# Reordering side work on ScalarE and VectorE in steps 4 to 10 of a token mixer, and a new wait on VectorE

## The chip, the cores and the metric

The kernel runs on one core of a Trainium2 chip. The metric is the device time of one execution in microseconds (us), as the median of several runs. The engines are called PE (TensorE), DVE (VectorE), ACT (ScalarE), POOL (GpSimd) and SP (SyncE, which issues the DMAs here).

## The reference

Input x is 2 batches of 1024 rows of 512. The reference is a block of two halves, each with a modulated layer norm in front and a gated residual behind it:

```
sa, ca, ga, sb, cb, gb = (silu(c) @ wmod) split in six
h = layernorm(x) * (1 + ca) + sa
x = x + ga * mixer(h)
h = layernorm(x) * (1 + cb) + sb
x = x + gb * ffn(h)
```

The mixer adds to each row a matrix product of the row half a sequence away (`roll(x) @ Wts.T * g + x * (1 - g)`), normalizes the sum, takes keys and values of 64 columns, forms `exp(-exp(tf) * sigmoid(k)) * v`, scans it along the sequence (`s = s * w + wkv`) and projects the states back to 512 columns. The ffn has a shared expert of 1408 columns and 32 routed experts of 352 columns, 4 for each token, with room for 64 rows in each. Everything is float32.

## The kernel before

Rows are tiled by 128: 16 tiles, 8 in each batch. Float32 products that need the precision are made as three products of a high and a low part (`wtsH`/`wtsL`, `hT`, `wguH`/`wguL`, `xsH`/`xsL`). There is no scheduler: each engine has a list of instructions written out by hand, and semaphores alone tie the lists together. An engine that meets a wait stops, with all that stands behind it in its list.

The mixer is a software pipeline of 22 steps, `for t in range(STEPS)` on each engine. The change lies in steps 5 to 9 of it. In step t:

- PE transposes the normalized rows of tile t+1 (turn "h"), multiplies tile t with the shift weights (`mixer`, L1642), projects the states of tile t-5 (`project`, L1664), transposes the mixed rows of tile t-1 ("xn") and the output rows of tile t-6 ("h2"). In steps 4, 8, 12, 16 the keys and values of four tiles follow (`keys_values`, L1655). From step 9 on there are router products (L1675), from step 10 on pieces of the shared expert (L1692, L1704).
- ACT copies the transposes out of PSUM (`take`: `hT` L743, `xnT` L748, `h2T` L758), normalizes the mixed rows (`norm_mixed`, L774 and L776) and the output rows (`norm_out`, L782 and L793). Its side work is `next_rows` (L768, the normalized rows of the second batch, `xhat`, 8 in steps 5 to 10) and `split_first` (L841 and L844, the high parts of the shared expert's first weights, steps 4 to 6). In step 5 it also copies a table of vectors, `rowT` (L736), out of PSUM.
- DVE takes the low part of the transposed rows (`h_lo`, L1064), adds the product to the mixed rows and takes their mean and variance (`mix_front`, L1156 to L1164), does the same for the residual of tile t-5 (`residual_sum`, L1169 to L1177), scales the output rows of tile t-7 (`scale_rows`, L1184), and makes the low parts of the first weights (`first_lo`, steps 6 to 8, L1198 and L1202). In step 7 `scale_weights` (L1070) makes the second batch's `wtsL`. In steps 4, 8, ... `kv_scan` (L1189, L1192) follows. `next_shift` is two small operations that `next_rows` needs.
- POOL raises the two variances of the step to the power -1/2 (`mixed_rstd` L605, `out_rstd` L612), then makes the mixed rows of tile t+1 (`mix_rows`, L629 and L633), then scales the residual and adds the shift to the output rows of tile t-7 (`scale_sum` L648, `h2_rows` L640).

The chain that goes round a tile is short hops between the engines. DVE's `mix_front` waits for POOL's `mix_rows`. The next product into the same PSUM bank waits for `mix_front`. ACT's `norm_mixed` and `norm_out` wait for POOL's powers, and these wait for DVE's variances. ACT's `hT` of the next step stands behind `norm_out` and behind whatever side work comes after it, and DVE's next step begins with `h_lo`, which waits for `hT`.

Of the kernel before, what the change touches and what calls it, by code (L numbers as in the profile page):

```python
# [59 lines left out]
def build(nc, x, Wk, Wv, Wo, Wts, gate, time_decay, time_first, ln_w, ln_b,  # L60
# [7 lines left out]
    BT = T // P  # L68
# [24 lines left out]
    with ExitStack() as ctx:  # L93
# [18 lines left out]
        NC0 = PARTS[0]  # L112
# [186 lines left out]
        ROWS = [[HB, 0, HB + 1, 1, HB + 2, HB + 3, 2, 3], [FIRST[k] for k in (0, 1, 4, 2, 5, 3, 6, 7)]]  # L299
# [16 lines left out]
        FFN_FROM = 10  # L316
# [42 lines left out]
        for q, t in enumerate(TURNS):  # L359
            k = T_BANKS[q % 3] if q < LATE_TURN else T_BANKS[(q - LATE_TURN) % 2]  # L360
# [93 lines left out]
        with nc.Block() as block:  # L454
# [263 lines left out]
            def _(act):  # L718
# [43 lines left out]
                def next_rows(i):  # L762

                    act.wait_ge(nb_ok, 1 if i >= HB else 2)
                    s = xslot(1, i)
                    act.wait_ge(mix_ok, s + 1)
                    turn_full(act, ("h", FIRST.index(s)))
                    a.activation(xhat[:, s, :], xres[:, BT + i, :], ACT.Identity, scale=rs[:, i:i + 1], bias=nb[:, i:i + 1]).then_inc(xrow_ok, 1)  # L768

                def norm_mixed(t):  # L770
                    r, at = mx[:, t % 3, :], slice(t % 2, t % 2 + 1)
                    act.wait_ge(rsx_ok, t + 1)
                    act.wait_ge(vex_ok, 2 * t + 2)
                    a.activation(nbx[:, at], negx[:, at], ACT.Copy, scale=rsx[:, at]).then_inc(nbx_ok, 1)  # L774
                    act.wait_ge(nbx_ok, t + 1)
                    a.activation(r, r, ACT.Identity, scale=rsx[:, at], bias=nbx[:, at]).then_inc(xn_ok, 1)  # L776
# [60 lines left out]
                def split_first(f):  # L837
                    if f == 0:
                        act.wait_ge(w_in, 48)
                    if f < NC0:  # L840
                        a.activation(wguH[f][:, :, :, :], wgu0[:, :, :, f * P:(f + 1) * P], ACT.Copy).then_inc(whi_ok, 1)  # L841
                        return
                    for q in range(NC0):
                        ins = a.activation(wdH[q][:, :], wd0[:, q, :], ACT.Copy)  # L844
                    ins.then_inc(whi_ok, 1)
# [102 lines left out]
                for t in range(STEPS):  # L948
                    g, s = divmod(t - FFN_FROM, GT)
                    for q in before_mixer(t):  # L950
                        take(q)
                    if t == BT - 1:
                        scale_weights(1)
                    if g >= 0 and s in (1, 2):
                        prod_hi(0, g, s - 1)
                    if g >= 0 and s < 2:
                        gate_only(0, g, s)
                    for q in amid(t) if t == 0 else []:
                        take(q)
                    if t < GT:  # L960
                        part_out(t + 3)
                    for q in ahead_of_outs(t) + (amid(t) if t else []):
                        take(q)
                    if t == 0:
                        turn_taken(act, ("kv",))
                        for c in range(C):
                            a.activation(kvW[:, c, :], kvT[:, c, :], ACT.Copy, scale=cols[:, LNW + c:LNW + c + 1]).then_inc(kvW_ok, 1)
                    if t == 4:
                        act.wait_ge(kvb_ok, 1)
                    if t in SPLIT_FIRST:  # L970
                        split_group(0, g + 1)

                    for k in {7: (2,), 8: (4,), 9: (6,), 10: (7,)}.get(t, ()):
                        next_rows(ROWS[1][k])
                    if t < NT:
                        norm_mixed(t)
                    if t in ROUTER_FIRST:
                        logits_out(router_group(t))
                    if 0 <= t - 5 < NT:
                        norm_out(t - 5)  # L980
                    if g >= 0 and s == 2:
                        exps(g)
                    if 4 <= t < 4 + NC0 + 1:
                        split_first(t - 4)

                    for k in {5: (0,), 6: (1,), 7: (3,), 8: (5,)}.get(t, ()):
                        next_rows(ROWS[1][k])
                    if scan_group(t) is not None:
                        decay_factor(scan_group(t))
                    for q in late(t):  # L990
                        take(q)
                    if router_group(t) is not None:
                        if t not in ROUTER_FIRST:
                            logits_out(router_group(t))
                        sigma_exp(router_group(t))
                        if t not in SPLIT_FIRST:
                            split_group(0, g + 1)
# [31 lines left out]
            def _(dve):  # L1029
# [24 lines left out]
                def next_shift(h):  # L1054

                    at = slice(h * HB, (h + 1) * HB)
                    link(v.tensor_tensor(neg1[:, at], mv1[:, at, 0], neg_one[:, at], ALU.mult))
                    dve.wait_ge(rsf_ok, 8 - h)
                    v.tensor_tensor(nb[:, at], neg1[:, at], rs[:, at], ALU.mult).then_inc(nb_ok, 1)
# [7 lines left out]
                def scale_weights(b):  # L1067
                    for c in range(C):
                        dve.wait_ge(wts_hi, b * C + c + 1)
                        v.scalar_tensor_tensor(wtsL[:, c, :], wtsT[:, c, :], dcol[:, b, K_1CA, c:c + 1],  # L1070
                                               wtsH[:, c, :].bitcast(F32), ALU.mult, ALU.subtract).then_inc(wts_lo, 1)
# [338 lines left out]
                for t in range(STEPS):  # L1410
                    g, s = divmod(t - FFN_FROM, GT)
                    if 1 < t + 1 < NT:
                        h_lo(t + 1)
                    if g > 0 and s == 0:
                        down(0, g - 1, 2)
                        down(0, g - 1, 3)
                    if g >= 0 and s == 0:
                        sigma_of(g)
                        shifted_logits(g)
                    if g >= 0 and s in (1, 2):  # L1420
                        gate_up(0, g, s - 1)
                    if t == 5:
                        next_shift(1)
                    if t == 7:
                        next_shift(0)
                    if t == 0:
                        dve.wait_ge(bias_full, 1)
                        link(v.tensor_scalar(kvbias[:, 0:1], modb[0:S, KVB_AT:KVB_AT + 1], 0.5, None, ALU.mult))
                        v.tensor_copy(kvbias[:, 1:2], modb[0:S, KVB_AT + 1:KVB_AT + 2]).then_inc(kvb_ok, 1)
                    if t == BT - 1:  # L1430
                        scale_weights(1)
                    if t == 17:
                        lo_group(0, g + 1)
                    if t < NT:
                        mix_front(t)
                    if 0 <= t - 5 < NT:
                        residual_sum(t - 5)
                    if t == 0:
                        for i in (2, 3):
                            first_stats(0, i)  # L1440
                        first_var(5)
                        for i in (2, 3):
                            first_rows(i)
                    if t >= 7:
                        scale_rows(t - 7)
                    if g >= 0 and s == 3:
                        top_experts(g)
                    if 6 <= t < 6 + NC0 + 1:
                        first_lo(t - 6)
                    if t == 4:  # L1450
                        gates()
                    for q in {2: FIRST[0:3], 3: FIRST[3:6], 5: FIRST[6:8]}.get(t, ()):
                        first_stats(1, q)
                    if t == 3:
                        first_var(6)
                    if t == 5:
                        first_var(7)
                    if g >= 0 and s == 2:
                        down(0, g, 0)
                        down(0, g, 1)  # L1460
                    if scan_group(t) is not None:
                        kv_scan(scan_group(t))
                    if t == 4:
                        output_vectors()
                    if router_group(t) is not None and t != 17:
                        lo_group(0, g + 1)
# [445 lines left out]
```

## Time and profile before

| | before |
|---|---|
| median of 3 runs | 710.15 us (709.39 to 710.7) |
| the profiled execution | 709.6 us |
| its span from first to last instruction | 707.8 us |
| mean granted clock of PE | 0.98 of full speed |
| busy share PE, DVE, ACT, POOL | 94%, 52%, 41%, 26% |

The profiled execution's time is 1.8 us longer than its span. Times of the trace below are us from the start of the span. A line of the timeline has a start, a duration, the engine, the line of the kernel, the operation with what it writes and reads, and, in brackets, how long the engine was idle before it and which instruction ended that.

### The profile page before, as it was taken

To read this page: it belongs to the slowest core of one execution; us is meant where nothing else is said; L and a number is where in the kernel's file an instruction comes from. 1 tells how busy PE (TensorE), PEld (TensorE's weight loads), DVE (VectorE), ACT (ScalarE), POOL (GpSimd) and SP (SyncE) were. 2 spreads that over 40 slices of the span, in tenths; PEclk is the share of its full clock that TensorE was granted. 3 is DMA by queue.
4 is the path that set the end of the run, shared out by engine and by line. 5 is a ranking of instruction groups with operands and counts; after the bars stand their busy time and mean duration, and the time that the engine had idled before them with its cause. 6 is when DMAs were issued, how large, how long until landed. Compare 5 with 4: busy or idle time off the path is not lost.

```text
span 707.8 us, 8884 instructions
## 1 busy us (share of the span) xinstructions
PE 668.3 (94%) x3218; PEld 464.7 (66%) x3218; DVE 365.3 (52%) x702; ACT 288.6 (41%) x552; POOL 185.3 (26%) x174
## 2 busy tenths in 40 slices
PE   4899688999998899999999999999999999999997
PEld 3666455767676667888665665666666666668875
DVE  3778677678687886764224222122132243225755
ACT  3445775666657543322324333232232252323231
POOL 1254475645627200000022222222222222110000
PEclk9799888999999999999999999999999999999999
DMA  7770200000222006304788888787799887716311
GB/s 274 247 249 0 77 16 31 15 31 30 75 90 106 28 1 228 144 1 181 258 274 272 273 271 273 256 291 261 246 343 311 273 276 253 230 22 238 119 55 65
DMA packets 50295, 118.27 MB, mean 167 GB/s; under 512 B 6904, under 2 KB 11084, under 8 KB 50252
## 3 DMA queue, kind: packets, MB, share of 16 engines
q1 hardware_dynamic: 45388, 109.31, 43.3%
q0 software_dynamic: 4864, 8.40, 5.4%
q8 instruction: 26, 0.43, 0.3%
q14 instruction: 17, 0.14, 0.1%
HBM read 100.87 MB, written 18.91 MB: 169 GB/s over the span
## 4 chain that ended last, share of the span: by engine, by line
PE 59%; DVE 4%; ACT 2%; issue 2%; POOL 1%; DMA 0%; DVEq 0%; POOLq 0%; ACTq 0%
PE bank L1692 26%; PE bank L1704 12%; PE bank L1747 11%; PE bank L1764 6%; PE bank L1735 2%; ACT xsH L866 1%; PE bank L1795 1%; PE bank L1753 1%; DVE prod L1227 1%; DVE xres L1265 1%; POOL ho L640 1%; ACT ytmp L917 1%; POOL xres L648 1%; DVE prodL L1229 0%; DVE egu L1329 0%
## 5 line engine op out<-in xcount | busy, mean ns | idle before, releaser
L1692 PE MATMUL bank<-xsH,wguH 128*128 128x512 f32 x352 | 143.4, 407 | 1.4 <-DVE xsL L1219 1.0
L1692 PE MATMUL bank<-xsL,wguH 128*128 128x512 f32 x352 | 137.6, 391 | 0.0
L1692 PE MATMUL bank<-xsH,wguL 128*128 128x512 f32 x352 | 137.3, 390 | 0.0
L1227 DVE TENSOR_TENSOR prod<-bank,silu 128x512 f32<-128x512 f32 x38 | 26.2, 690 | 111.6 <-PE bank L1692 91.8
L1692 PEld LDWEIGHTS bank<-xsH,wguH 128*128 128x128 f32 x352 | 66.3, 188 | 26.1 <-issue 11.1
L1704 PE MATMUL bank<-wdH,prodH 128*128 128x512 f32 x176 | 73.5, 418 | 6.5 <-DVE prodL L1229 4.4
L1747 PE MATMUL bank<-egu,xeT 128*64 128x352 f32 x512 | 79.3, 462 | 0.0
L698 POOL DMA_INDIRECT expert_sums<-ye,slot_to x32 | 48.9, 1528 | 115.5 <-DMA expert_sums<-ye,slot_to 89.7
L880 ACT ACTIVATE prodH<-prod 128x512 fp32r<-128x512 f32 x38 | 24.0, 631 | 127.8 <-DVE prod L1227 127.8
L1692 PEld LDWEIGHTS bank<-xsL,wguH 128*128 128x128 f32 x352 | 66.1, 188 | 14.6
L1692 PEld LDWEIGHTS bank<-xsH,wguL 128*128 128x128 f32 x352 | 66.3, 188 | 12.8 <-issue 0.7
L705 POOL DMA_INDIRECT xg<-h_rows,slot_tok x16 | 17.2, 1076 | 213.6 <-DVE slot_w L1373 89.9
L1704 PE MATMUL bank<-wdH,prodL 128*128 128x512 f32 x176 | 68.9, 392 | 0.0
L1704 PE MATMUL bank<-wdL,prodH 128*128 128x512 f32 x176 | 68.7, 391 | 0.0
L1747 PEld LDWEIGHTS bank<-egu,xeT 128*64 128x64 f32 x512 | 35.3, 137 | 39.7 <-issue 39.7
L874 ACT ACTIVATE silu<-bank 128x512 f32<-128x512 f32 x44 | 26.3, 598 | 84.7 <-PE bank L1692 83.2
L1219 DVE TENSOR_TENSOR xsL<-h2T,xsH 128x512 fp32r<-128x512 f32 x64 | 46.3, 769 | 10.4 <-ACT xsH L866 10.4
L1253 DVE TENSOR_TENSOR xres<-ytmp,xres 128x512 f32<-128x512 f32 x44 | 29.9, 690 | 42.1 <-ACT ytmp L917 41.7
L1642 PE MATMUL bank<-wtsH,hT 128*128 128x512 f32 x128 | 48.0, 438 | 2.5 <-DVE mx L1156 2.5
L1704 PEld LDWEIGHTS bank<-wdH,prodH 128*128 128x128 f32 x176 | 33.1, 188 | 23.7 <-issue 6.8
L917 ACT ACTIVATE ytmp<-bank,sigma 128x512 f32<-128x512 f32 x44 | 29.7, 685 | 42.3 <-PE bank L1704 42.2
L1764 PE MATMUL bank<-ed,epT 128*64 128x512 f32 (+1 forms) x192 | 44.8, 600 | 0.3 <-issue 0.3
(220 smaller groups left out, 998.2 us busy)
## 6 DMA issues: line engine op xcount, KB each, us to landing
egu<-in_L_ffn_Wg_dram SPq DMA_DIRECT2D x32, 704.0 KB, 5.6
egu<-in_L_ffn_Wu_dram SPq DMA_DIRECT2D x32, 704.0 KB, 7.5
ed<-in_L_ffn_Wd_dram SPq DMA_DIRECT2D x32, 512.0 KB, 4.9
h2T<-in_L_wmod_dram SPq DMA_DIRECT2D x6, 1024.0 KB, 9.0
ed<-in_L_ffn_Wd_dram SPq DMA_DIRECT2D x32, 192.0 KB, 5.7
h_rows<-ho SPq DMA_DIRECT2D x16, 256.0 KB, 2.0
expert_sums<-ye SPq DMA_DIRECT2D x16, 256.0 KB, 8.8
out_dram<-xres SPq DMA_DIRECT2D x16, 256.0 KB, 2.1
```

The source lines that it names most:

```text
L698: gp.indirect_dma_start(sums_dram[:, :], bass.IndirectOffsetOnAxis(slot_to[0:n, e, j:j + 1], axis=0), ye[0:n, :], None, bounds_check=B * T ...
L874: a.activation(silu[:, :], gB[:, :], ACT.Silu).then_inc(silu_ok, 1)
L880: a.activation(prodH[f][:, :], src[:, :], ACT.Copy).then_inc(phi_ok, 1)
L917: a.activation(taken(p, g, m)[:, :], dB[m % 2][:, :], ACT.Copy, scale=sigma[:, i:i + 1]).then_inc(d_used[m % 2], 1)
L1219: v.tensor_tensor(xsL[:, c, :], h2T[:, g, c, :], xsH[:, c, :].bitcast(F32), ALU.subtract).then_inc(xlo_ok, 1)
L1227: v.tensor_tensor(to[:, :], uB[:, :], silu[:, :], ALU.mult).then_inc(prod_ok, 1)
L1253: v.tensor_tensor(xres[:, i, :], taken(p, g, m)[:, :], xres[:, i, :], ALU.add).then_inc(x_acc, 1)
L1642: ins = mm.matmul(s_bank[k][:, :], l[:, c, :], r[:, c, :], start=(n == 0), stop=(n == 3 * C - 1))
L1692: ins = mm.matmul(bk[:, :], l[f][:, w, c, :], r[:, c, :], start=(k == 0), stop=(k == 3 * C - 1))
L1704: ins = mm.matmul(dB[m % 2][:, :], l[f][:, m * P:(m + 1) * P], r[f][:, :], start=(f == 0 and k == 0), stop=(f == nf - 1 and k == 2))
L1747: ins = mm.matmul(bk[side, 0:F], xeT[:, c, side], egu[:, e, w, c, :], start=(c == 0), stop=(c == C - 1))
L1764: ins = mm.matmul(eyB[side, :], epT[0:n, c, side], ed[0:n, e, c, :], start=(c == 0), stop=(c == len(FC) - 1))
```

## The change

On ACT the side work moves. All eight `next_rows` now stand in front of `norm_mixed`, in steps 5, 6, 7, 8, 8, 9, 9 and 10. Before, four of them (in steps 5 to 8) stood behind `norm_out`. `split_first` moves from behind `norm_out` to between `norm_mixed` and `norm_out`.

On DVE `scale_weights(1)` of step 7 moves from in front of `mix_front(7)` to behind it, where it is still in front of `residual_sum(2)`. `next_shift(0)` moves from the start of step 7 to behind `residual_sum(1)` in step 6. And in steps 6 to 9 DVE waits for the step's second power on POOL (`rsh_ok`) before it goes on to `scale_rows`, `first_lo` and what follows.

No operation is added or removed, and no transfer is touched. The order of PE, POOL and SP stays.

```diff
-                    for k in {7: (2,), 8: (4,), 9: (6,), 10: (7,)}.get(t, ()):
+                    for k in {5: (0,), 6: (1,), 7: (2,), 8: (3, 4), 9: (5, 6), 10: (7,)}.get(t, ()):
                         next_rows(ROWS[1][k])
                     if t < NT:
                         norm_mixed(t)
+                    if 4 <= t < 4 + NC0 + 1:
+                        split_first(t - 4)
                     if t in ROUTER_FIRST:
                         logits_out(router_group(t))
                     if 0 <= t - 5 < NT:
                         norm_out(t - 5)
                     if g >= 0 and s == 2:
                         exps(g)
-                    if 4 <= t < 4 + NC0 + 1:
-                        split_first(t - 4)
-
-                    for k in {5: (0,), 6: (1,), 7: (3,), 8: (5,)}.get(t, ()):
-                        next_rows(ROWS[1][k])
...
                     if t == 5:
                         next_shift(1)
-                    if t == 7:
-                        next_shift(0)
...
-                    if t == BT - 1:
-                        scale_weights(1)
                     if t == 17:
                         lo_group(0, g + 1)
                     if t < NT:
                         mix_front(t)
+                    if t == BT - 1:
+                        scale_weights(1)
                     if 0 <= t - 5 < NT:
                         residual_sum(t - 5)
+                    if t == 6:
+                        next_shift(0)
...
+                    if 6 <= t < FFN_FROM:
+
+                        dve.wait_ge(rsh_ok, t - 4)
                     if t >= 7:
                         scale_rows(t - 7)
```

## Rows read from the trace of the kernel before

**Rows 1.** Busy time in stretches: length, busy us (count) by engine, PEclk, DMA.

```profile
123.00:134.00 11.00, 11.00 (x52) 8.31 (x51) 7.79 (x21) 6.41 (x13) 6.71 (x6) 1.00 0.00 1
...
89.57:94.20 4.63, 4.63 (x13) 3.49 (x14) 4.46 (x11) 2.37 (x6) 2.13 (x3) 0.63 0.00 2
97.60:101.10 3.50, 3.50 (x8) 1.57 (x9) 3.33 (x10) 2.06 (x4) 2.16 (x3) 1.00 0.20 75
```

**Rows 2.** Timeline of PE: the start of mixer(8) and of project(4).

```profile
89.57 0.79 PE L1642 MATMUL bank<-wtsH,hT 128*128 128x512 f32 x1 [2.46 <-DVE mx L1156]
...
110.36 2.07 PE L1664 MATMUL bank<-woT,states 64*128 64x512 f32 x2 [0.68 <-DVE mx L1156]
```

**Rows 3.** Timeline of ACT, steps 5 and 6 and the start of step 7.

```profile
70.63 0.29 ACT L774 ACTIVATE nbx<-negx,rsx 128x1 f32<-128x1 f32 x1 [0.90 <-POOL rsx L605]
...
72.44 0.29 ACT L782 ACTIVATE nbh<-negh,rsh 128x1 f32<-128x1 f32 x1 [0.67 <-POOL rsh L612]
...
73.55 1.04 ACT L841 ACTIVATE wguH<-wgu 128x1024 fp32r<-128x1024 f32 x1
...
75.20 0.25 ACT L736 ACTIVATE rowT<-bank 64x128 f32<-64x128 f32 x1
...
79.12 0.29 ACT L774 ACTIVATE nbx<-negx,rsx 128x1 f32<-128x1 f32 x1 [1.30 <-POOL rsx L605]
...
81.85 0.29 ACT L782 ACTIVATE nbh<-negh,rsh 128x1 f32<-128x1 f32 x1 [1.58 <-POOL rsh L612]
...
82.96 1.14 ACT L844 ACTIVATE wdH<-wd 128x512 fp32r<-128x512 f32 x2
...
84.70 0.57 ACT L743 ACTIVATE hT<-bank 128x512 fp32r<-128x512 f32 x1
```

**Rows 4.** Waits of ACT from 45 to 125: us in total, times, longest.

```profile
ACT nbx L774 <- POOL rsx L605: 11.8, 8, 2.9
```

**Rows 5.** Timeline of DVE, steps 6 to 9.

```profile
80.20 1.22 DVE L1198 TENSOR_TENSOR wguL<-wgu,wguH 128x1024 fp32r<-128x1024 f32 x1
...
86.19 2.73 DVE L1070 SCALAR_TENSOR_TENSOR wtsL<-h2T,dcol,wtsH 128x512 fp32r<-128x512 f32 x4
88.84 0.68 DVE L1156 TENSOR_TENSOR mx<-bank,mx 128x512 f32<-128x512 f32 x1
...
92.39 0.16 DVE L1177 TENSOR_TENSOR veh<-mvh,eps 128x1 f32<-128x1 f32 x1
...
93.06 1.22 DVE L1198 TENSOR_TENSOR wguL<-wgu,wguH 128x1024 fp32r<-128x1024 f32 x1
...
96.85 0.69 DVE L1156 TENSOR_TENSOR mx<-bank,mx 128x512 f32<-128x512 f32 x1 [0.15 <-POOL mx L633]
...
100.95 0.15 DVE L1177 TENSOR_TENSOR veh<-mvh,eps 128x1 f32<-128x1 f32 x1
...
109.64 0.67 DVE L1156 TENSOR_TENSOR mx<-bank,mx 128x512 f32<-128x512 f32 x1
```

**Rows 6.** Timeline of POOL, steps 6 and 7.

```profile
78.55 0.54 POOL L605 TENSOR_TENSOR rsx<-vex,neg_half 128x1 f32<-128x1 f32 x1 [2.58 <-DVE vex L1164]
80.36 1.46 POOL L612 TENSOR_TENSOR rsh<-veh,neg_half 128x1 f32<-128x1 f32 x1 [1.27 <-DVE veh L1177]
...
92.62 0.93 POOL L612 TENSOR_TENSOR rsh<-veh,neg_half 128x1 f32<-128x1 f32 x1 [1.27 <-DVE veh L1177]
93.52 1.88 POOL L629 TENSOR_TENSOR mx<-xhat,bc 128x512 f32<-128x512 f32 x1
```

**Rows 7.** Timelines of POOL and DVE where both are released by one power.

```profile
38.48 1.30 POOL L629 TENSOR_TENSOR mx<-xhat,bc 128x512 f32<-128x512 f32 x1
...
38.55 2.92 DVE L1051 TENSOR_SCALAR xhat<-xres,mv,rs 128x512 f32<-128x512 f32 x2 [0.82 <-POOL rs L600]
```

**Rows 8.** Timeline of DVE: four subtractions beside POOL, and a scan alone.

```profile
117.27 5.26 DVE L1219 TENSOR_TENSOR xsL<-h2T,xsH 128x512 fp32r<-128x512 f32 x4 [2.30 <-ACT xsH L866]
...
153.72 1.22 DVE L1192 TENSOR_TENSOR_SCAN states<-wcol,kE 64x512 f32<-64x512 f32 x1
```

## The prediction

> **What bounds the kernel now.** I read the busy time by stretches first. PE is the engine that sets the time: from step 11 on it is busy in 11.00 of 11.00 us at the full clock [rows 1]. In the steps before that it isn't. In mixer(8) the granted clock is 0.63 of full speed, that is, much of it ran at 1.2 GHz and the rest at 2.4, and it took 4.63 us [rows 1], after an idle time of 2.46 us [rows 2]. So only what happens up to step 10 can be shortened by this change, and whatever is gained there reaches the end as a shift: behind it PE has no hole to swallow a gain and none to give more.
>
> I then read PE's timeline for what ends its waits. mixer(8) and project(4) wait for DVE's `mx` [rows 2]. So next come the timelines of ACT, DVE and POOL, hop by hop. ACT's list has idle times that end with POOL's powers: 0.67 to 1.58 us in steps 5 and 6 [rows 3], and 11.8 us in eight waits for the first power alone [rows 4]. DVE's own list shows `wtsL` in front of the `mx` that PE waits for [rows 5].
>
> The third thing to see is a lock between DVE and POOL. A power takes 0.54 us alone, 0.93 or 1.46 us when a DVE operation with two operands in SBUF runs [rows 6]. The 1.46 us one ends at 81.82, 0.40 after `wguL` ended at 81.42 [rows 5, 6]. The product that began at 93.52 ends at 95.40, 1.12 after the `wguL` of 93.06 ended at 94.28 [rows 5, 6]. Four `xsL` took 5.26 us, 1.3 each [rows 8], where half of a `wguL` of 1024 columns would be 0.6 [rows 5]. So such operations and POOL's products don't run together: the second to start waits for the whole of the first. And where one power releases both, POOL's next product, which starts before the power is quite over, wins: it took 1.30 us, undisturbed, while two DVE operations released by the same power took 2.92 [rows 7].
>
> **The change part by part.**
>
> Step 5, ACT. `next_rows(0)` (the 0.8 us `xhat`) goes into the 0.90 us that `norm_mixed` waits [rows 3]: nothing. `split_first(1)`, 1.04 us, goes in front of `norm_out`, whose wait is 0.67 us [rows 3]. Two instructions in a row overlap by some 0.1 (on DVE `wtsL` ends at 88.92 and `mx` starts at 88.84 [rows 5]; on ACT I take the same), so `norm_out` is 1.04 - 0.67 - 0.1, some 0.2 to 0.3, later; I take 0.2. Both vanish from between `norm_out` and `rowT`, where they took 75.20 - 73.55 = 1.65 [rows 3]. `rowT` and the `hT` behind it come 1.65 - 0.2 = 1.45 earlier, and so do `h_lo`, `mix_front(6)` and the powers of step 6. `rowT` also starts the transfer of vectors, which comes earlier by as much.
>
> Step 6. The second `xhat` is hidden in 1.30 us, `wdH` in the wait for the second power [rows 3]. The new wait keeps `wguL` off this power, which is then 0.54 in place of 1.46, so `norm_out` could come 1.45 + 0.92 = 2.37 earlier; `wdH` (1.14) needs 0.3 of that. Behind it 84.70 - 82.96 = 1.74 vanish [rows 3]: `hT` of step 7 comes 2.05 + 1.74 = 3.8 earlier, at 80.9. POOL gains less. The power starts at 78.9 and ends at 79.45. `mix_rows` starts and wins the lock, 1.25, to 80.7; `wguL` follows, to 81.85; the second product, 1.12 behind it, ends at 82.95. So `mix_front(7)` starts at 83.0.
>
> Step 7, DVE. `wtsL` starts half of 88.84 to 92.39 [rows 5] after that, at 84.8. Its first quarter is done at 85.5, and mixer(8) can start at 85.6 in place of 89.57: 4.0 earlier, since the swap puts `mx` out of its way. `residual_sum(2)` still stands behind the 2.65 of `wtsL` (88.84 - 86.19 [rows 5]). Its `veh` is at 83.0 + 3.55 + 2.65 = 89.2 in place of 92.39: 3.2 earlier.
>
> The wait of step 7. From `veh` to the `mx` of step 8 it took 96.85 - 92.39 = 4.46 [rows 5]: `scale_rows` and `wguL` ran while the power did, and delayed it. Now `scale_rows`, `first_lo`, `h_lo` and `mix_front(8)` are queued behind the wait, and PE's `keys_values` waits for the last. The power ends 0.77 after `veh`; POOL's product takes the lock, 1.23; `scale_rows` 0.6; POOL's second product 1.12; `wguL` 1.15; `h_lo` 0.6. That is 5.4 to 5.5, 0.9 more than before. `mx` of step 8 comes at 94.6 in place of 96.85: 2.3 earlier. The gain of 0.39 on the power goes to ACT alone.
>
> Step 8. From `mx` to `veh` it was 4.1, against 3.55 in step 7 [rows 5]; POOL's last product now ends nearer, and I take 3.7: `veh` at 98.3. Behind the wait all is in turns with POOL: 0.77 + 1.23 + 0.6 (`scale_rows`) + 1.12 + 0.6 (`wdL`) + 1.12 + 0.6 (`wdL`) + 1.12 + 0.6 (`kE`) + 1.2 (the scan, 1.22 alone [rows 8]) + 0.6 (`h_lo`) = 9.5, against 109.64 - 100.95 = 8.7 [rows 5]. `mx` of step 9 comes at 107.8 in place of 109.64: 1.9 earlier. Who wins the first turn does not matter much here, the turns add up to the same. ACT is no limit: its list is 3.8 ahead from step 7 on and loses two `xhat` from behind `norm_out`; the doubled ones in steps 8 and 9 (1.5 us) stand in the waits of [rows 4].
>
> PE in steps 8 and 9. `keys_values` waits for that `mx`, to 95.3 (97.60 before [rows 1]), after some 3 us of idle. Before, it ran at the full clock in 3.50 [rows 1]. Mixer(8) cost 4.63 x (1 - 0.63) = 1.7 in clock after a like idle time [rows 1, 2]. From both sides: 3.5 to 5.2. I take 5.2, as the idle time is nearer to that one. It ends at 100.5, and 110.36 - 0.68 - 101.10 = 8.6 later [rows 1, 2] PE is ready for project(4), at 109.1 at the latest, or waits for `mx` to 108.5. Against 110.36 that is 1.3 to 1.9 earlier.
>
> Step 9. The wait saves 0.39 on the power again and loses it to the lock in front of `xsL`, which goes in turns with POOL as before [rows 8]. From here all engines are ahead by about the same.
>
> The swap of `next_shift` is two operations of 0.16 us: it lets `next_rows(2)` stand in step 7, and costs nothing while DVE waits for the power anyway, 0.3 if it didn't.
>
> Sum: 1.7 us (1.3 to 1.9 by its own terms). On the profiled execution, 709.6 with a span of 707.8, that is 707.9. The median shown, 710.15, is 0.55 above it, and from there it is 708.4.
>
> The Trainium skill speaks against the new wait ("SBUF — State Buffer", section "Who interferes with whom"): two-input DVE operations and GpSimd's reads share one lock, held for a whole instruction, and whoever issues first blocks the other fully. The trace agrees: 1.12 us from the end of `wguL` to the end of the product behind it [rows 5, 6]. By it, DVE's work is not hidden behind the power, it only changes the instruction that it is blocked by.
>
> **The rivals.**
>
> *The turns cost nothing.* If DVE's operations, once released, don't hold up POOL and aren't held up, the 0.9 and 0.8 of steps 7 and 8 stay. Then the gain is that of `veh` in step 7, 3.2, and two powers 0.39 shorter: 3.6 to 4.0 us, 706.3. For it: DVE and POOL both have idle time. Against: every overlap in [rows 5 to 8].
>
> *Nothing to measure.* The gain is there in step 7 and is eaten by steps 8 and 9: if the turns there are 0.5 longer each than I count, 0.3 to 1.0 is left, 709.6. For it: 4.0 at mixer(8) is down to 1.7 at project(4) by my own sum, and a turn of 0.6 is an estimate from half a `wguL`, read to 0.1 at best, with five of them in step 8.
>
> *Slower by PE's clock.* PE is idle 3 us in front of `keys_values`. If it then stays at 1.2 GHz through all of it and through mixer(9), the one takes 7.0 in place of 5.2 and the other 4.63 in place of 2.9: project(4) at 109.1 + 1.8 + 1.7 = 112.6, 2.2 late, 712.4. It decides from 1.3 us of further loss on. Against: mixer(8) rose to the full clock before its end, as 0.63 is well over half [rows 1]. The skill ("Perfetto Trace Analysis", section "Matmul Optimizations") says that the matmul engine scales its power with use and wants its work back to back; the idle time in front of mixer(8) agrees.
>
> **How the numbers follow.** My sum 0.5; no turns 0.2; nothing to measure 0.22; slower 0.08. What this measurement can tell from no change is about 0.2%, 1.4 us. My sum's own spread, about 0.7 us to either side, falls below that in 3 of 10 cases. Faster: 0.5 x 0.7 + 0.2 = 0.55. Same: 0.22 + 0.15 = 0.37. Slower 0.08. The range reaches from 705.8 (the rival without turns, half a us past its 706.3) to 710.3 (nothing left).
>
> **What the changed profile would show.** `hT` of step 6 at 73.9 and of step 7 at 80.9; mixer(8) near 85.6; the powers `rsh` of steps 6 to 9 at 0.54; `scale_rows` of steps 7 to 9 at 1.7 or more, and POOL's L633 lengthened by it; `mx` of step 8 near 94.6 and of step 9 near 107.8; project(4) near 108.7. If `scale_rows` stays under 0.8, the lock was read wrongly and the time is lower. If `keys_values` takes over 6 us, it is the clock and the time is higher.

## The result, and the profile after

| | before | after |
|---|---|---|
| median of 9 runs each | 710.68 us (709.39 to 711.39) | 708.15 us (706.44 to 709.28) |
| the profiled execution | 709.6 us | 708.15 us |
| its span | 707.8 us | 706.3 us |
| busy share PE, DVE, ACT, POOL | 94%, 52%, 41%, 26% | 95%, 53%, 41%, 26% |

The ratio is 0.9969, with a 95% interval from 0.9959 to 0.9978: the change makes the kernel 2.2 us faster (1.6 to 2.9, the interval times 710.68). The prediction was 708.4, a gain of 1.75 on the 710.15 that three runs had given.

The path is followed in the order of the prediction. The line number of one and the same operation differs by up to 3 between the kernels. First ACT's timeline of after, in steps 5 to 7. The last line is the power's reader in step 7.

```profile
72.68 0.28 ACT L782 ACTIVATE nbh<-negh,rsh 128x1 f32<-128x1 f32 x1
73.93 0.58 ACT L743 ACTIVATE hT<-bank 128x512 fp32r<-128x512 f32 x1
...
79.80 0.28 ACT L782 ACTIVATE nbh<-negh,rsh 128x1 f32<-128x1 f32 x1
...
80.89 0.58 ACT L743 ACTIVATE hT<-bank 128x512 fp32r<-128x512 f32 x1
...
90.08 0.29 ACT L782 ACTIVATE nbh<-negh,rsh 128x1 f32<-128x1 f32 x1 [2.56 <-POOL rsh L612]
```

`norm_out` of step 5 (72.68) comes 0.24 later than in [rows 3], because `split_first` now stands in front of it; 0.2 was predicted. `hT` follows at 73.93. One step on, `hT` is at 80.89, where it was at 84.70 [rows 3].

Next DVE's timeline of after, steps 6 to 9.

```profile
79.53 2.29 DVE L1195 TENSOR_TENSOR wguL<-wgu,wguH 128x1024 fp32r<-128x1024 f32 x1 [0.38 <-POOL rsh L612]
...
83.05 0.69 DVE L1153 TENSOR_TENSOR mx<-bank,mx 128x512 f32<-128x512 f32 x1 [0.64 <-POOL mx L633]
...
84.87 2.74 DVE L1067 SCALAR_TENSOR_TENSOR wtsL<-h2T,dcol,wtsH 128x512 fp32r<-128x512 f32 x4
...
89.27 0.15 DVE L1174 TENSOR_TENSOR veh<-mvh,eps 128x1 f32<-128x1 f32 x1
90.08 1.75 DVE L1181 TENSOR_TENSOR ho<-ho,bc 128x512 f32<-128x512 f32 x1 [0.66 <-POOL rsh L612]
91.75 2.29 DVE L1195 TENSOR_TENSOR wguL<-wgu,wguH 128x1024 fp32r<-128x1024 f32 x1
...
94.57 0.67 DVE L1153 TENSOR_TENSOR mx<-bank,mx 128x512 f32<-128x512 f32 x1
...
98.14 0.15 DVE L1174 TENSOR_TENSOR veh<-mvh,eps 128x1 f32<-128x1 f32 x1
...
104.02 1.75 DVE L1186 TENSOR_TENSOR kE<-vV,kE 64x512 f32<-64x512 f32 x1
...
107.60 0.67 DVE L1153 TENSOR_TENSOR mx<-bank,mx 128x512 f32<-128x512 f32 x1
...
109.48 0.69 DVE L1166 TENSOR_TENSOR xres<-bank,xres 128x512 f32<-128x512 f32 x1
...
113.90 5.56 DVE L1216 TENSOR_TENSOR xsL<-h2T,xsH 128x512 fp32r<-128x512 f32 x4
```

These lines answer to [rows 5], and two more of DVE's timeline of before, steps 7 and 8, go beside them.

```profile
92.45 0.68 DVE L1184 TENSOR_TENSOR ho<-ho,bc 128x512 f32<-128x512 f32 x1
...
106.08 0.84 DVE L1189 TENSOR_TENSOR kE<-vV,kE 64x512 f32<-64x512 f32 x1 [2.07 <-ACT kE L819]
```

The waits that end with `rsh` are the new one: `wguL` and `scale_rows` (L1181, `ho`) no longer run beside the power. What they pay shows in their own durations. `wguL` takes 2.29 where it took 1.22 [rows 5], and `scale_rows` 1.75 where it took 0.68. From `veh` to the `mx` of the next step it is 94.57 - 89.27 = 5.30 in step 7 (4.46 before) and 107.60 - 98.14 = 9.46 in step 8 (8.69 before, with a wait of 2.07 for ACT's `kE`, which in after is gone).

POOL's side of step 7, from its timeline of after, says what they wait for.

```profile
89.50 0.55 POOL L612 TENSOR_TENSOR rsh<-veh,neg_half 128x1 f32<-128x1 f32 x1 [3.47 <-DVE veh L1174]
90.02 1.27 POOL L629 TENSOR_TENSOR mx<-xhat,bc 128x512 f32<-128x512 f32 x1
91.36 1.60 POOL L633 TENSOR_TENSOR mx<-mx,bc 128x512 f32<-128x512 f32 x1
```

The power is 0.55 in place of 0.93 [rows 6]. The product behind it starts at 90.02, 0.06 ahead of `scale_rows`, and ends at 91.29 undisturbed. `scale_rows` ends at 91.83, 0.54 after it, and the second product at 92.96, 1.13 after `scale_rows`. Each waits for the whole of the other.

Last PE, in its timeline of after and in stretches of after (length, busy us and count of PE, weight load, DVE, ACT and POOL, granted clock, DMA share, GB/s).

```profile
85.76 0.47 PE L1642 MATMUL bank<-wtsH,hT 128*128 128x512 f32 x1 [2.64 <-DVE wtsL L1067]
...
95.29 5.40 PE L1655 MATMUL bank<-xnT,kvW 128*128 128x512 f32 x8 [2.87 <-DVE mx L1153]
...
108.32 1.12 PE L1664 MATMUL bank<-woT,states 64*128 64x512 f32 x2
...
111.51 0.79 PE L1642 MATMUL bank<-wtsH,hT 128*128 128x512 f32 x1 [1.47 <-ACT logits L824]
...
254.52 1.94 PE L1786 MATMUL bank<-ed,xeT 128*128 128x512 f32 x2 [0.76 <-DVE ed L1315]
...
258.40 0.63 PE L1692 MATMUL bank<-xsH,wguL 128*128 128x512 f32 x1
...
260.49 0.39 PE L1692 MATMUL bank<-xsH,wguH 128*128 128x512 f32 x1
```

```profile
85.76:90.39 4.63, 4.63 (x13) 3.41 (x14) 3.86 (x9) 2.03 (x5) 1.16 (x3) 0.63 0.06 22
95.29:100.69 5.40, 5.40 (x10) 2.33 (x11) 4.56 (x11) 2.35 (x5) 3.90 (x5) 0.68 0.13 49
123.00:134.00 11.00, 11.00 (x53) 8.33 (x52) 7.83 (x20) 6.59 (x15) 7.66 (x8) 1.00 0.06 24
...
258.00:260.00 2.00, 2.00 (x6) 1.61 (x5) 1.75 (x3) 1.87 (x4) 0.00 (x0) 0.50 0.00 0
```

mixer(8) comes 3.81 earlier than in [rows 2], at the same granted clock, 0.63, and in the same 4.63 us as in [rows 1]. `keys_values` comes 97.60 - 95.29 = 2.31 earlier and, after an idle time of 2.87, takes 5.40 us at 0.68. In before it took 3.70, after 1.36; the stretch in [rows 1] ends 0.2 ahead of its end. DVE doesn't wait for what this delays: its `kE` starts at 104.02 without a wait. project(4) starts 2.04 earlier and runs at the full clock, 1.12, where it took 2.07 [rows 2].

These are lines of before, PE's first and then DVE's, for `keys_values` and for what follows project(4).

```profile
97.60 3.70 PE L1655 MATMUL bank<-xnT,kvW 128*128 128x512 f32 x8 [1.36 <-DVE mx L1156]
...
113.55 0.80 PE L1642 MATMUL bank<-wtsH,hT 128*128 128x512 f32 x1
...
121.98 0.50 PE L1692 MATMUL bank<-xsH,wguH 128*128 128x512 f32 x1 [0.73 <-DVE xsL L1219]
```

```profile
112.47 0.69 DVE L1169 TENSOR_TENSOR xres<-bank,xres 128x512 f32<-128x512 f32 x1 [0.95 <-PE bank L1664]
```

Mixer(10) starts 113.55 - 111.51 = 2.04 earlier, no more than project(4) does: in after it waits 1.47 for ACT's `logits`, which stand behind `norm_mixed(9)`. In both kernels it starts 3.91 behind the `mx` of step 9. The clock of project(4) acts by another way. In before `residual_sum(4)` waits 0.95 for project(4), in after it doesn't (L1166, 109.48), and `xsL` starts at 113.90 in place of 117.27 [rows 8]. So PE's waits for `xsL` in step 10 (0.23 and 0.73 us in before) are gone, while mixer(10) itself takes 5.41 from its start to project(5), in place of 4.50. At the first product of mixer(11) the gain is 127.49 - 124.84 = 2.65 by the two timelines.

That gain doesn't all reach the end. These are the same three instructions in PE's timeline of before, and a stretch of before with its work at about 258 to 262.

```profile
257.26 1.94 PE L1786 MATMUL bank<-ed,xeT 128*128 128x512 f32 x2 [0.75 <-DVE ed L1318]
...
260.98 0.39 PE L1692 MATMUL bank<-xsH,wguL 128*128 128x512 f32 x1
...
262.12 0.39 PE L1692 MATMUL bank<-xsH,wguH 128*128 128x512 f32 x1
```

```profile
260.00:262.00 2.00, 2.00 (x8) 1.15 (x7) 1.62 (x2) 2.00 (x5) 0.00 (x0) 1.00 0.00 0
```

The gain is 257.26 - 254.52 = 2.74 at the first of them and 262.12 - 260.49 = 1.63 at the last. Between them the products of after take 0.63 each at a clock of 0.50, and those of before 0.39 at 1.00. In both PE had been idle 0.75 or 0.76 us just ahead, until the same instruction of DVE. It doesn't follow the parts of the change: of the ten kernels traced (the experiments follow below), after, e2 and e6 show 0.63 at this place, and the other seven 0.39. So the profiled pair differs by 1.5 us in span, while the stretch that the edit changes gained about 2.7.

### The profile page after: what moved, and what is told of

Its sections match the earlier page's. It is cut to its first block, busy times and chain, and to the rows that moved or that the text cites. A ratio compares the mean times of both kernels' runs of the same rounds, so it can differ in the third digit from the quotient of the medians.

```text
span 706.3 us, 8887 instructions
## 1 busy us (share of the span) xinstructions
PE 669.5 (95%) x3218; PEld 466.2 (66%) x3218; DVE 371.3 (53%) x702; ACT 288.6 (41%) x552; POOL 186.0 (26%) x174
## 4 chain that ended last, share of the span: by engine, by line
PE 64%; DVE 5%; ACT 3%; issue 2%; POOL 2%; DMA 0%; DVEq 0%; ACTq 0%; POOLq 0%
PE bank L1692 28%; PE bank L1704 12%; PE bank L1747 11%; PE bank L1764 6%; PE bank L1735 2%; ACT xsH L866 1%; PE bank L1795 1%; PE bank L1753 1%; DVE prod L1224 1%; DVE xres L1262 1%; DVE prodL L1226 1%; POOL ho L640 1%; ACT ytmp L917 1%; POOL xres L648 1%; PE bank L1655 1%
```

## The experiments

Each kernel computes the whole reference. Ratios are to the kernel before, on the same chip, with 95% intervals. The first four runs shared one chip (before: median 709.92), the last four another (710.2).

The first 68 us, in which no edit moves anything, are up to 2.7 us longer in one trace than in another: the `mx` of step 5 starts between 66.87 (e6) and 69.58 (e8). Each kernel has one trace, so whether that goes with the execution or with the kernel was not shown; the executions of one kernel spread as far (e8: 706.42 to 709.47). So the table of the traces counts us from that `mx`.

| kernel | hT of step 7 | `rsh` of step 6 took | mixer(8) | mx of step 8 | mx of step 9 | project(4), took | mixer(11) |
|---|---|---|---|---|---|---|---|
| before | 16.62 | 1.46 | 21.49 | 28.77 | 41.56 | 42.28, 2.07 | 59.41 |
| after | 12.76 | 0.55 | 17.63 | 26.44 | 39.47 | 40.19, 1.12 | 56.71 |
| e1 | 12.75 | 0.54 | 17.43 | 25.40 | 38.18 | 38.91, 1.12 | 55.07 |
| e2 | 15.71 | 0.54 | 20.58 | 28.72 | 41.75 | 42.47, 2.07 | 59.54 |
| e3 | 13.42 | 1.46 | 18.39 | 25.67 | 38.46 | 39.19, 2.07 | 56.28 |
| e4 | 15.71 | 0.54 | 19.61 | 27.59 | 40.39 | 41.11, 1.35 | 57.50 |
| e5 | 15.72 | 0.54 | 20.33 | 27.62 | 40.43 | 41.15, 2.07 | 58.24 |
| e6 | 12.76 | 0.54 | 17.84 | 25.11 | 37.91 | 38.63, 2.07 | 55.74 |
| e7 | 12.76 | 0.54 | 17.83 | 25.12 | 36.69 | 37.41, 1.22 | 53.64 |
| e8 | 12.76 | 0.54 | 18.01 | 26.15 | 39.19 | 39.92, 1.12 | 56.49 |

**e1: the changed kernel without its wait.**

```diff
-                    if 6 <= t < FFN_FROM:
-                        dve.wait_ge(rsh_ok, t - 4)
```

> The changed kernel without the new wait on VectorE; all moves of side work stay. Theory (the wait gives back part of the gain by turns with GpSimd): scale_rows and first_lo run beside the second power again, which lengthens it to 0.9 or more, but GpSimd's two products are no longer held up by them. From veh of step 7 to mx of step 8 4.46 us as before the change, in place of 5.3; mx of step 8 near 93.7 (94.57 with the wait), mx of step 9 near 106.7 (107.60). About 1 us below the changed kernel, so some 3.2 us or 0.45% below the kernel before. Rival (the short powers are what pays): norm_out is 0.4 us later in each of steps 7 to 9 and 0.7 in step 6, mx of step 9 later than 107.6, and the kernel 0.5 to 1 us above the changed one, 0.2% below the kernel before or less.

Median 706.73, ratio 0.9955 (0.9941 to 0.9968), 1.0 us below the changed kernel's ratio. The two intervals overlap, so the times alone don't separate them. The trace does. DVE's timeline of e1, step 7:

```profile
89.98 0.15 DVE L1174 TENSOR_TENSOR veh<-mvh,eps 128x1 f32<-128x1 f32 x1
90.05 0.69 DVE L1181 TENSOR_TENSOR ho<-ho,bc 128x512 f32<-128x512 f32 x1
90.65 1.22 DVE L1195 TENSOR_TENSOR wguL<-wgu,wguH 128x1024 fp32r<-128x1024 f32 x1
...
94.45 0.69 DVE L1153 TENSOR_TENSOR mx<-bank,mx 128x512 f32<-128x512 f32 x1 [0.86 <-POOL mx L633]
```

From `veh` to `mx` it is 4.47, against 5.30 in after. `scale_rows` and `wguL` are back at 0.69 and 1.22, and here `mx` waits for POOL, in after it did not. By the `mx` of step 9 e1 is 39.47 - 38.18 = 1.29 ahead. And the power of step 6 is 0.54 without the wait, which neither the prediction nor this expectation (0.9 or more) had.

**e2: the wait alone, on the kernel before.**

```diff
+                    if 6 <= t < FFN_FROM:
+                        dve.wait_ge(rsh_ok, t - 4)
                     if t >= 7:
                         scale_rows(t - 7)
```

> The kernel before with the new wait alone, no side work moved. Theory: the power of step 6 falls from 1.46 to 0.54, and hT of step 7 comes 0.9 earlier; then the turns of steps 7 and 8 cost 0.9 and 0.8. Sum 0.8 us slower at mx of step 9 (109.64 before), minus nothing else: between no change and 0.1% slower. Rival (the wait pays by itself): 0.4 to 0.9 us gained in each of four steps, 1.5 to 2 us faster, mx of step 9 at 108 or earlier.

Median 710.07, ratio 0.9999 (0.999 to 1.0008): no difference. The trace shows both halves. `hT` of step 7 comes 0.91 earlier, the power's 0.92. By the `mx` of step 8 nothing of it is left (28.72 against 28.77), and by that of step 9 it is 0.19 behind, where 0.8 was expected: from `mx` to `veh` of step 8 it takes 0.53 less than in before, which the expectation left out.

**e3: ScalarE's moves alone, on the kernel before.** The diff is the first of the two parts shown with the change.

```diff
-                    for k in {7: (2,), 8: (4,), 9: (6,), 10: (7,)}.get(t, ()):
+                    for k in {5: (0,), 6: (1,), 7: (2,), 8: (3, 4), 9: (5, 6), 10: (7,)}.get(t, ()):
...
+                    if 4 <= t < 4 + NC0 + 1:
+                        split_first(t - 4)
```

> The kernel before with the moves on ScalarE alone (next_rows and split_first); VectorE's list as before, no wait. Theory: hT of step 7 comes at 81.5 (84.70 before); wtsL then stands in front of mx again, mx of step 7 near 85.5 (88.84), mixer(8) near 86.2 (89.57), veh of step 7 near 89.0, mx of step 8 near 93.5 and mx of step 9 near 106.4: some 3.2 us or 0.45% below the kernel before, as much as with VectorE's swap and without the wait, and more than the whole change. Rival (VectorE's swap is where mixer(8)'s 4 us come from): mixer(8) keeps waiting for mx, and less than half of the change's gain is left, 0.15% or less.

Median 707.29, ratio 0.9961 (0.9947 to 0.9974), 2.8 us. mixer(8) is 3.10 earlier than before, project(4) 3.09 and mixer(11) 3.13: the gain passes through steps 7 to 10 undiminished. This one part is worth as much as the whole change. Which of the two moves on ACT it owes that to was not separated.

**e4: VectorE's order alone (the swap and `next_shift`), without the wait.**

```diff
-                    if t == 7:
-                        next_shift(0)
...
-                    if t == BT - 1:
-                        scale_weights(1)
...
                     if t < NT:
                         mix_front(t)
+                    if t == BT - 1:
+                        scale_weights(1)
                     if 0 <= t - 5 < NT:
                         residual_sum(t - 5)
+                    if t == 6:
+                        next_shift(0)
```

> The kernel before with VectorE's new order alone (scale_weights behind mix_front of step 7, next_shift in step 6); no wait, ScalarE's list as before. Theory: hT of step 7 stays at 84.70, so mx of step 7 comes at 85.9 and mixer(8) at 88.5, 1.1 us earlier, but residual_sum(2) still stands behind wtsL and veh of step 7 gains 0.3 at most: the time stays within 0.1% of the kernel before. Rival (mixer(8) sets the pace): 1 us or more below the kernel before.

Median 709.05, ratio 0.9979 (0.9968 to 0.9989), 1.5 us, which the expectation had ruled out. That is the rival's size. Its reason, mixer(8), is not borne out: the power of step 6 took 0.54 without any wait, and e5, without the swap, gains as much.

**e5: `next_shift` alone.**

```diff
-                    if t == 7:
-                        next_shift(0)
...
                     if 0 <= t - 5 < NT:
                         residual_sum(t - 5)
+                    if t == 6:
+                        next_shift(0)
```

> The kernel before with one thing moved: the two small operations of next_shift(0), from the start of step 7 to behind residual_sum(2 tiles of step 6), in front of first_lo. Theory: they take VectorE's turn while the power of step 6 starts, so the power comes before the 1.2 us weight remainder and takes 0.54 in place of 1.46; hT of step 7 comes 0.9 earlier after mx of step 5 (15.7 in place of 16.6), and so does mx of step 9 (40.6 in place of 41.6). 0.9 us or 0.13% below the kernel before, more by some 0.7 if project(4) then meets a faster clock. Rival: two operations of 0.16 us are worth nothing, the power stays at 1.46.

Median 707.85, ratio 0.9971 (0.996 to 0.9981). DVE's and POOL's timelines of e5 in step 6 show how two operations of 0.16 us do that.

```profile
81.07 0.15 DVE L1177 TENSOR_TENSOR veh<-mvh,eps 128x1 f32<-128x1 f32 x1
81.14 0.15 DVE L1057 TENSOR_TENSOR neg<-mv,neg_one 128x4 f32<-128x4 f32 x1
81.33 0.17 DVE L1059 TENSOR_TENSOR nb<-neg,rs 128x4 f32<-128x4 f32 x1
81.43 1.21 DVE L1198 TENSOR_TENSOR wguL<-wgu,wguH 128x1024 fp32r<-128x1024 f32 x1
```

```profile
81.30 0.54 POOL L612 TENSOR_TENSOR rsh<-veh,neg_half 128x1 f32<-128x1 f32 x1 [1.27 <-DVE veh L1177]
81.81 1.96 POOL L629 TENSOR_TENSOR mx<-xhat,bc 128x512 f32<-128x512 f32 x1
```

They hold `wguL` back until 81.43, and the power has started at 81.30. In before `wguL` started at 80.20 and the power at 80.36 [rows 5, 6]: it came second and took 1.46. Now it takes 0.54, as in all five kernels with `next_shift` moved and no wait (e1, e4, e5, e6, e7). And `wguL`, which starts 0.41 before the power's end, takes its undisturbed 1.21: POOL's products hold up a DVE operation here, this small power does not. The trace's gain is 59.41 - 58.24 = 1.17 at mixer(11), and the measured ratio says 1.3 to 2.8. What is beyond 1.2 I can't place.

**e6: the change without the wait and without the swap** (ScalarE's moves and `next_shift`). The diff is to the changed kernel.

```diff
-                    if t < NT:
-                        mix_front(t)
                     if t == BT - 1:
                         scale_weights(1)
+                    if t < NT:
+                        mix_front(t)
...
-                    if 6 <= t < FFN_FROM:
-                        dve.wait_ge(rsh_ok, t - 4)
```

> The changed kernel without the wait and with scale_weights(1) in front of mix_front again: ScalarE's moves and next_shift in step 6 remain. Theory (residual_sum sets the pace, not mixer(8)): mixer(8) starts later than with the swap, but residual_sum(2) no longer stands behind both. mx of step 8 25.0 after mx of step 5 (25.4 with the swap, 26.4 for the changed kernel), mx of step 9 37.8 (38.2, 39.5): 0.4 us below the kernel without the wait, 3.6 us or 0.50% below the kernel before. Rival (the swap is what pays): mixer(8) comes later and takes all behind it along, 1 us or more above the kernel without the wait.

Median 705.75, ratio 0.9942 (0.9928 to 0.9955), 4.1 us. It is level with e1 or ahead of it: mixer(8) is 0.41 later without the swap, and the `mx` of step 8 is 0.29 earlier.

**e8: e6 with the wait.**

```diff
+                    if 6 <= t < FFN_FROM:
+                        dve.wait_ge(rsh_ok, t - 4)
```

> As the kernel without wait and swap, with the wait alone put back. Theory: the wait costs what it costs in the changed kernel, 0.9 us from veh of step 7 to mx of step 8 (5.3 in place of 4.46) and as much again to mx of step 9 in part: mx of step 9 38.8 to 39.1 after mx of step 5, 1.0 to 1.3 us above its twin without the wait, 2.5 us or 0.35% below the kernel before. Rival: within 0.3 us of its twin.

Median 708.21, ratio 0.9973 (0.9963 to 0.9982). The intervals of e6 and e8 are apart: the wait costs 0.31%, 2.2 us. The traces give 39.19 - 37.91 = 1.28 of that at the `mx` of step 9 (1.29 between e1 and after), and 56.49 - 55.74 = 0.75 at mixer(11), as project(4) takes 1.12 in e8 and 2.07 in e6. Beside the changed kernel (0.9969) e8 shows the swap once more: no difference that can be measured, and 0.28 at the `mx` of step 9 in e8's favour.

**e7: e6 with ScalarE's decay factor of step 8 in front of `norm_out`.** This is not a test of the prediction but of the next bound. In before DVE waited 2.07 us in step 8 for `kE` of ACT (L819), and in e6 still 1.37.

```diff
+                    if t == 8:
+                        decay_factor(1)
                     if 0 <= t - 5 < NT:
                         norm_out(t - 5)
...
-                    if scan_group(t) is not None:
+                    if scan_group(t) is not None and t != 8:
                         decay_factor(scan_group(t))
```

> As the kernel without wait and swap, with the three activations of decay_factor(1) in front of norm_out(3) in step 8 on ScalarE, in the 1.05 us that ScalarE waits there for the power. Theory: the scan of step 8 ends 1.0 to 1.2 us earlier, mx of step 9 36.7 after mx of step 5 in place of 37.8, and project(4) comes 0.9 earlier, until the router's products set its start: 4.4 us or 0.62% below the kernel before. Rival: norm_out(3) is 1.2 us later, and with it the transposes of its rows and the router, so that project(4) gains nothing.

Median 703.74, ratio 0.992 (0.9906 to 0.9933), 5.7 us: the fastest of all, and 1.3 us more than expected. That excess was not tested; project(4) takes 1.22 here and 2.07 in e6. One row of DVE's timeline of e6, and of e7, shows the wait go.

```profile
100.51 1.55 DVE L1186 TENSOR_TENSOR kE<-vV,kE 64x512 f32<-64x512 f32 x1 [1.37 <-ACT kE L819]
```

```profile
99.83 1.77 DVE L1188 TENSOR_TENSOR kE<-vV,kE 64x512 f32<-64x512 f32 x1
```

The `mx` of step 9 is 37.91 - 36.69 = 1.22 earlier than in e6.

## Why the prediction was right

**The mechanism, step by step.** Predicted and measured: `hT` at 73.9 and 80.9, measured 73.93 and 80.89; `mx` of step 7 at 83.0, measured 83.05; mixer(8) at 85.6, measured 85.76; `veh` at 89.2, measured 89.27; `mx` of step 8 at 94.6, measured 94.57; `mx` of step 9 at 107.8, measured 107.60. `scale_rows` took 1.75 (predicted: 1.7 or more). The steps on DVE, ACT and POOL held to 0.2 us, because the lock, read from overlaps in the trace of before, gave the length of each turn. The Trainium skill's rule of the shared lock ("SBUF — State Buffer", section "Who interferes with whom") agrees with the turns between DVE's operations and POOL's products, as with the 1.13 us from the end of `scale_rows` to the end of the product behind it. That the second waits for the whole of the first does not hold in e5, where the first is the power: `wguL` beside it takes 1.21.

**The rivals.** *The turns cost nothing* fell: 5.30 and 9.46 in the two steps, 0.84 and 0.77 over before, where 0.9 and 0.8 were predicted. What it assumed of the two steps comes true without the wait (e1, e6): they are back at 4.46 or 4.47 and about 8.7. The reason is another, as `scale_rows` and `wguL` then start ahead of POOL's product, and the powers of steps 7 and 8 stay at 0.93. That 0.9942 is 706.1 when set against 710.2, next to that rival's 706.3, is in part luck. *Nothing to measure* is outside the interval. *Slower by PE's clock* fell: `keys_values` took 5.40, not 7.0, and mixer(9) behind it ran at the full clock, its products at 0.39.

**A term that was left out.** The sum ends at project(4)'s start, 1.3 to 1.9 earlier (2.04 measured), and takes step 10 as a plain shift. project(4)'s clock was not counted, 1.12 in place of 2.07, nor what it does: `residual_sum(4)` and `xsL` come earlier, PE's waits for `xsL` go, and mixer(10) runs 0.91 longer. The gain at mixer(11) is 2.7, not 1.7.

The ten traces bear this out. Mixer(10) starts 3.90 or 3.91 behind the `mx` of step 9 in all of them, whatever project(4) took. Mixer(11) starts 17.79 to 17.85 behind that `mx` in the five with 2.07, and 16.89 to 17.30 in the five with 1.12 to 1.35.

**A step that was too simple.** "Whatever is gained there reaches the end as a shift" holds for the order of work, and not for the clock: 1.1 of the 2.7 went at 257 to 260 in the profiled execution, and 1.5 is left in the span. The two errors nearly cancel in this pair, which is luck. Over nine runs each the gain is 2.2, between the two. That 708.4 lies so near the median of 708.15 is luck as well, as the median of before moved from 710.15 to 710.68. What the working got right is the gain up to the `mx` of step 9, 1.9 (2.04 measured).

**A credit given to the wrong part.** The 0.92 of step 6's power was put down to the wait, and `next_shift` was costed at nothing. e4 and e5 show that `next_shift` alone shortens that power, by holding `wguL` back until 0.13 us after the power has started. In the changed kernel the wait then finds nothing left to save in step 6, and what it saves elsewhere (0.39 in step 7) goes to ACT, which isn't late.

**What each part is worth**, at the `mx` of step 9, from the table: ScalarE's moves 41.56 - 38.46 = 3.10; `next_shift` on top of them 38.46 - 37.91 = 0.55; the wait -1.28 (e8 against e6); the swap -0.28 (after against e8). These lead from before over e3, e6 and e8 to after, so they add up to after's 2.09 whatever each is worth; in another order the parts differ. Alone, `next_shift` gains 1.13 (e5) and the wait loses 0.19 (e2), since there the wait itself saves the 0.92 of step 6. The swap gives mixer(8) an earlier start, and pays nothing in any of three pairs (after and e8, e1 and e6, e4 and e5): `residual_sum`, which sets `veh` and with it step 8, stands behind both `mix_front` and `wtsL` in either order. The prediction said as much of `veh`, and counted no more for it. In after DVE is also idle for 0.64 in front of the `mx` of step 7, time that `wtsL` fills where it stands in front.

**What stays open.** Why the same work after the same idle time gets the full clock in one execution and half in another. Two lines for project(4), from PE's timelines of e1 and e3, both after 1.38 us of idle:

```profile
107.96 1.12 PE L1661 MATMUL bank<-woT,states 64*128 64x512 f32 x2 [1.38 <-DVE mx L1153]
```

```profile
106.92 2.07 PE L1661 MATMUL bank<-woT,states 64*128 64x512 f32 x2 [1.38 <-DVE mx L1153]
```

In the runs at hand, those with 5.40 us of `keys_values` ahead show 1.12, but so does e1 with 3.70, and a rule from ten executions would be a guess. The extra of e5 beyond its trace, and what the 2.2 us between e6 and e8 have beyond theirs, may be of this kind or of the first 68 us, which was not shown.

## What to carry to other kernels

Before a wait is added to keep one engine's work off another's short instruction, look at which instruction that work meets instead: here it met a product of 1.27 us in place of a power of 0.55, and the chain waited for it. Where a race for a lock is decided by a tenth of a microsecond, a small operation put in front can decide it without a wait. And a change in three parts should be run in three parts: ScalarE's moves and `next_shift` together gave 4.1 us. Of that the wait took back about half, and the swap added nothing that could be measured.

## What the runs showed of the hardware

Where one power on POOL releases both POOL's next product and DVE, POOL's product was first: it starts 0.03 us before the power's recorded end (90.02 against 89.50 + 0.55), and DVE 0.03 after it (90.08). The same order stands in steps 6 to 9 of all three kernels with the wait (after, e2, e8). Two operations of 0.15 and 0.17 us on DVE are enough to turn a power of 1.46 us into one of 0.54. A power that has begun does not hold up DVE as a product does: 1.21 for `wguL` beside the one, 2.29 behind the other. And a clock lost or kept costs about 1 us or less at a place: 0.95 at project(4), of which 0.5 to 1.0 is left at mixer(11), and 1.1 at 257.
